# Earlier pick-0 one-hots, matrix exponential links beside the expert tiles, and rotations that wait for them

**Trace summary.** One profiled execution on the slowest core, in us unless ns is written; L12 is line 12 of the kernel. 1 busy time (PEld: TensorE's weight loads), 2 busy tenths in 40 slices (PEclk: granted clock), 3 DMA queues, 4 the chain that ended last, 5 costly groups with the idle time before them and its releaser, 6 DMA issues.

```text
span 409.0 us, 6984 instructions
## 1 busy us (share of the span) xinstructions
PE 301.0 (74%) x2375; PEld 238.0 (58%) x2375; DVE 297.4 (73%) x611; ACT 248.7 (61%) x394; POOL 273.6 (67%) x297
## 2 busy tenths in 40 slices
PE   1374689877776769669798978899999999982000
PEld 0152358766555658557466855688888888871000
DVE  3896952996399858999535559988988888951047
ACT  3288355866477678449535664998878878750000
POOL 6017683769668986467854897736777777777850
PEclk9996978989898698889899998999999999996555
DMA  8969420005200151000132112544548786211263
GB/s 181 165 144 236 115 83 2 2 2 156 81 4 2 45 169 29 6 2 13 19 81 67 22 28 45 106 128 96 149 103 107 153 107 107 100 53 52 66 179 103
DMA packets 29074, 33.84 MB, mean 83 GB/s; under 512 B 5936, under 2 KB 21793, under 8 KB 29040
## 3 DMA queue, kind: packets, MB, share of 16 engines
q1 hardware_dynamic: 25198, 25.50, 24.2%
q0 software_dynamic: 3840, 7.90, 11.8%
q10 hardware_dynamic: 2, 0.00, 0.0%
HBM read 17.04 MB, written 6.06 MB: 56 GB/s over the span
## 4 chain that ended last, share of the span: by engine, by line
PE 16%; DVE 16%; POOL 15%; issue 8%; DMA 6%; SPq 3%; ACT 2%; DVEq 0%; POOLq 0%; ACTq 0%
POOL expert_rows L623 10%; DMA expert_rows<-yo,rt_room 4%; POOL xt L565 4%; DVE nm L1615 2%; DVE ot L1685 2%; DMA hidl<-expert_rows 1%; PE ps L809 1%; PE ps L857 1%; SPq L311 1%; DVE back L1913 1%; DVE xs L1919 1%; PE ps L988 1%; SPq L296 1%; DVE qk L1592 1%; PE ps L810 1%
## 5 line engine op out<-in xcount | busy, mean ns | idle before, releaser
L583 POOL TENSOR_TENSOR p<-pe,p 128x512 f16<-128x512 f32 x64 | 75.5, 1191 | 36.2 <-ACT pe L1295 25.4
L623 POOL DMA_INDIRECT expert_rows<-yo,rt_room x60 | 60.1, 1001 | 25.1 <-issue 15.2
L565 POOL DMA_INDIRECT xt<-z_rows,rt_room x60 | 58.9, 982 | 16.8 <-issue 15.4
L1615 DVE TENSOR_REDUCE nm<-ps 128x4 f32<-128x512 f32 x64 | 42.4, 686 | 27.0 <-PE ps L721 26.6
L1295 ACT ACTIVATE pe<-ps,small 128x512 f32<-128x512 f32 x64 | 44.1, 689 | 24.4 <-PE ps L747 24.1
L718 PE MATMUL ps<-bs,identh 128*128 128x512 bf16 x64 | 29.6, 462 | 20.6 <-DVE nm L1615 13.2
L1295 ACT ACTIVATE p<-ps,small 128x512 f16<-128x512 f32 x64 | 44.2, 690 | 0.0
L1893 DVE TENSOR_TENSOR hidl<-ps,hidh 128x1024 fp32r<-128x1024 f32 x30 | 36.5, 1219 | 7.8 <-ACT hidh L1367 7.8
L742 PE MATMUL ps<-idr,bt_r 128*128 128x256 f32 x128 | 35.7, 363 | 5.6 <-DMA q_even<-mvz 3.3
L1364 ACT ACTIVATE ps<-ps,bias 128x512 f32<-128x512 f32 x60 | 37.4, 662 | 0.6 <-PE ps L1038 0.5
L1367 ACT ACTIVATE hidh<-ps 128x1024 fp32r<-128x1024 f32 x30 | 30.8, 1027 | 1.0
(11 more groups left out here) (327 smaller groups left out, 855.3 us busy)
## 6 DMA issues: line engine op xcount, KB each, us to landing
wr<-in_w_cat SPq DMA_DIRECT2D x15, 512.0 KB, 4.0
k<-ks SPq DMA_DIRECT2D x18, 128.0 KB, 2.4
q_even<-qz SPq DMA_DIRECT2D x6, 256.0 KB, 4.2
q_odd<-qz SPq DMA_DIRECT2D x6, 256.0 KB, 5.7
q_even<-qz SPq DMA_DIRECT2D x12, 128.0 KB, 2.3
q_odd<-qz SPq DMA_DIRECT2D x12, 128.0 KB, 2.5
back<-expert_rows SPq DMA_DIRECT2D x4, 258.0 KB, 4.6
hidl<-expert_rows SPq DMA_DIRECT2D x4, 258.0 KB, 5.5
```

The source lines that it names most:

```text
L565: nc.gpsimd.indirect_dma_start(xt[:, t % XRING, i, :], None, z_rows, bass.IndirectOffsetOnAxis(ap=from_row[:, m:m + 1], axis=0)).then_inc( ...
L583: nc.gpsimd.tensor_tensor(p2[:, n % 2, c], pe[:, n % 2, c], p1[:, n % 2, c], ALU.subtract).then_inc(s["p2_done"], 1)
L623: nc.gpsimd.indirect_dma_start(expert_rows, bass.IndirectOffsetOnAxis(ap=to_row[:, t * TB + i:t * TB + i + 1], axis=0), yo[:, t % YRING, i ...
L1615: V.tensor_reduce(nm[:, h % 2, 4 * g:4 * g + 4, i4], ps[:, g, :].rearrange("p (i c) -> p i c", c=P), AX.X, ALU.max, negate=True).then_inc( ...
```

**Starting point.**

- time, median of 3: 413.51 us (410.26 to 414.99)
- the profiled execution: 410.79 us, span 409.0 us
- TensorE busy: 301.0 us (74%)
- VectorE busy: 297.4 us (73%)
- ScalarE busy: 248.7 us (61%)
- GpSimd busy: 273.6 us (67%)
- mean granted TensorE clock: 0.891
- TensorE busy in 280 to 360 us: 80.0 of 80 us
- GpSimd busy in 280 to 360 us: 61.4 of 80 us, with about 0.3 us of issue between two indirect DMAs

**Computes.**

```python
x = L0_attn_x                                   # (4, 512, 128)
xn = _layernorm(x, axis=-1)
x = x + attention(xn) + ffn(xn)
...
# ffn(x):  (x: its input, E = 8 experts, K = 2 picks, DF = 512, NROT = 3)
xn = layernorm(x) * ln_g + ln_b
abel = gelu(xn @ abel_w + abel_b)
logits = xn @ gate_w_moe + gate_b_moe
tw, ti = jax.lax.top_k(logits, K)
tw = softmax(tw)
wdense = sum(tw[..., None] * onehot(ti), axis=2)
h = gelu(einsum('bsd,edf->besf', xn, w1) + b1)
eo = einsum('besf,efd->besd', h, w2) + b2
moe = einsum('besd,bse->bsd', eo, wdense)
rot = expm(gens[0])
for i in range(1, NROT):
    rot = rot @ expm(gens[i])
nonabel = moe @ rot
g = sigmoid(concatenate([abel, nonabel]) @ mix_w + mix_b)
return residual + abel * (1 - g) + nonabel * g
```

**Change tried.** The 4 one-hot rounds are split by pick, with a buffer of its own for each pick: rounds 0 and 1 (pick 0) move from batch 2 to pairs 4 and 5 of batch 1, rounds 2 and 3 are at pairs 0 and 1 of batch 2, and the rows of the slots are known at pair 3 rather than 5. Row gathers begin at pair 20 rather than 22, so that 18 rather than 16 are issued beside the attention. Of the 20 links, 5 stay in batch 3 (pairs 3 to 7) and 2 are put around the last values, 13 beside steps 0 to 4 of the expert tiles; their PSUM bank changes from 1 to 7 (links 0 to 6) and 6 (links 7 to 19). Tiles 0 to 5 are rotated and stored in steps 5 to 7, two in each, the others as before; the transposed outputs of the tiles (`yT`) get three more buffers.

```diff
@@ -161,8 +161,9 @@
-        offs = k_1[:, :, :].bitcast(f16).rearrange("p n c -> p (n c)")[:, 0:NPICK * NT * P].rearrange("p (j c) -> p j c", c=P)
-        blks = qk32_0[:, :, :].bitcast(f16).rearrange("p a c -> p (a c)")[:, 0:NPICK * NT * NSLOT_BLK].rearrange("p (j c) -> p j c", c=NSLOT_BLK)
+        halves = lambda a, n: a[:, 0:NT * n].rearrange("p (j c) -> p j c", c=n)
+        offs = [halves(win_t[:, S:3 * S].bitcast(f16), P), halves(k_1[:, :, :].bitcast(f16).rearrange("p n c -> p (n c)"), P)]
+        blks = [halves(lin_t[:, S:2 * S].bitcast(f16), NSLOT_BLK), halves(qk32_0[:, :, :].bitcast(f16).rearrange("p a c -> p (a c)"), NSLOT_BLK)]
         late = win_t[:, 3 * S:4 * S]
...
@@ -196,6 +197,7 @@
         ab = sg("ab", [P, 2, S], f32)
+        y_of = [yT[:, 0, :], yT[:, 1, :]] + [room[:, i * S:(i + 1) * S] for i in range(3)]
         imix = sg("imix", [P, ROW], f32)
...
@@ -259,8 +261,12 @@
         ROWS_AHEAD = TB * XRING
-        ROWS_AT = {22: (0,), 23: (1,)}
-        ROWS_AT.update({n: (2 * (n - 23), 2 * (n - 23) + 1) for n in range(24, 31)})
+        ROWS_AT = {20: (0,), 21: (1,), 22: (2,), 23: (3,)}
+        ROWS_AT.update({n: (2 * (n - 22), 2 * (n - 22) + 1) for n in range(24, 31)})
+        YLATE = len(y_of)
+        TURNED_AT = {u: (u - 2,) for u in range(8, NTILE + 2)}
+        TURNED_AT.update({5: (0, 1), 6: (2, 3), 7: (4, 5)})
+        EXPM_BESIDE, EXPM_TURN = 5, 7
         EXPM_STEPS = EXPM_DEGREE + 1 + 2 * EXPM_SQUARINGS + 3
...
@@ -630,9 +636,9 @@
             for u in range(NTILE + 2):
-                if u >= 2:
-                    expert_rows_out(u - 2, 0)
-                    expert_rows_out(u - 2, 1)
+                for t in TURNED_AT.get(u, ()):
+                    expert_rows_out(t, 0)
+                    expert_rows_out(t, 1)
                 if 1 <= u <= NTILE - XRING:
...
@@ -828,8 +834,8 @@
                     k, t = divmod(j, NT)
-                    last = mm(ps[:, 7, k * NSLOT_BLK:(k + 1) * NSLOT_BLK], offs[:, j, :], blks[:, j, :], start=(t == 0), stop=(t == NT - 1))
-                if c == ONE_HOTS - 1:
+                    last = mm(ps[:, 7, k * NSLOT_BLK:(k + 1) * NSLOT_BLK], offs[k][:, t, :], blks[k][:, t, :], start=(t == 0), stop=(t == NT - 1))
+                if c % 2:
                     last.then_inc(s["rank_ps"], 1)
...
@@ -845,23 +851,27 @@
                 gen = wm[:, M_GEN * P:(M_GEN + NG) * P].rearrange("p (i c) -> p i c", c=P)
-                o = ps[:, 1, 0:NG * P].rearrange("p (i c) -> p i c", c=P)
+                banks = [ps[:, 7 if n < EXPM_TURN else 6, 0:NG * P].rearrange("p (i c) -> p i c", c=P) for n in range(EXPM_STEPS)]
                 te.wait_ge(s["expm_seed"], 1)
-                te.wait_ge(s["max_taken"], 2 * NPAIR * NB)
+                te.wait_ge(s["negmaxT_done"], NHALF)
+                o = banks[0]
                 for i in range(NG):
...
                 k = 0
-                for _ in range(EXPM_DEGREE - 1):
+                for d in range(EXPM_DEGREE - 1):
+                    o = banks[1 + d]
                     for i in range(NG):
...
                     k += 1
+                o = banks[EXPM_DEGREE]
                 for i in range(NG):
...
                 for _ in range(EXPM_SQUARINGS):
+                    o = banks[EXPM_STEPS - 1]
                     for i in range(NG):
...
@@ -927,14 +937,16 @@
                             scores_for_max(h + 2, i4, g)
-                        if b == NB - 1 and p >= 1:
-                            expm_step()
                     n = b * NPAIR + p
...
                         te.wait_ge(s["logit_made"], 1)
+                    if b == 1 and p == 7:
+                        te.wait_ge(s["negmaxT_done"], 5)
+                        slots_inverted(0)
+                        slots_inverted(1)
                     if p != 1:
...
@@ -964,22 +976,20 @@
                             te.wait_ge(s["qk32_done"], 2 * (b + 2) + (1 if j == 0 else 2))
-                        if h + 1 == NHALF - 2:
-                            te.wait_ge(s["rank_taken"], 2)
+                        if h + 1 >= 5:
+                            te.wait_ge(s["rank_taken"], 2 if h + 1 == 5 else 3)
                         negmax_rows(h + 1)
...
                         ranks()
-                    if b == 2 and p == 3:
+                    if b == 2 and p == 2:
                         te.wait_ge(s["negmaxT_done"], 6)
-                        for c in range(ONE_HOTS - 1):
-                            slots_inverted(c)
-                    if b == 2 and p == 4:
-                        slots_inverted(ONE_HOTS - 1)
+                        slots_inverted(2)
+                        slots_inverted(3)
                     if b == NB - 1:
                         beside_last_batch(p)
-                        if p >= 1:
+                        if p >= NPAIR - EXPM_BESIDE:
                             expm_step()
...
@@ -1005,16 +1015,17 @@
                 gate(b, 2 + b)
+            expm_step()
             values(NB - 1, NPAIR - 1)
+            expm_step()
             te.wait_ge(s["lin_free"], LIN_STEPS * NB)
...
             x_turned(0)
-            te.wait_ge(s["ex_done"], EXPM_STEPS)
             gate_hidden(NB - 1, 1)
-            te.wait_ge(s["negmaxT_done"], NHALF)
+            te.wait_ge(s["ex_done"], EXPM_TURN)
             project(1, 7)
...
@@ -1036,6 +1047,8 @@
                         mm(o, wl[:, u % 2, w], xh[:, u % 2, :], start=False, stop=True).then_inc(s["h_ps"], 1)
+                    if 1 <= u <= 4:
+                        expm_step()
...
@@ -1072,16 +1085,17 @@
                 if t == 0 and j == 0:
-                    te.wait_ge(s["proj_added"], NB)
+                    te.wait_ge(s["ex_done"], EXPM_STEPS)
                 else:
...
                     c = slice((2 * j + i) * P, (2 * j + i + 1) * P)
-                    last = mm(ps[:, 6, i * ROW:(i + 1) * ROW], yT[:, t % 2, c], rr[:, :], start=True, stop=True)
+                    last = mm(ps[:, 6, i * ROW:(i + 1) * ROW], y_of[t % YLATE][:, c], rr[:, :], start=True, stop=True)
                 last.then_inc(s["rot_ps"], 1)
...
             for u in range(NTILE + 2):
+                turned = TURNED_AT.get(u, ())
                 if u + 1 < NTILE:
...
@@ -1091,12 +1105,19 @@
                     second_layer(u - 1)
-                if u >= 2:
-                    rotated(u - 2, 0)
+                for t in turned[:-1]:
+                    rotated(t, 0)
+                    rotated(t, 1)
+                for t in turned[-1:]:
+                    rotated(t, 0)
                 if 1 <= u < NTILE:
                     second_layer(u - 1)
-                if u >= 2:
-                    rotated(u - 2, 1)
+                if u == 0:
+                    te.wait_ge(s["proj_added"], NB)
+                if u <= 4:
+                    expm_step()
+                for t in turned[-1:]:
+                    rotated(t, 1)
                 if u < 3 * NB:
...
@@ -1250,6 +1271,8 @@
                         act.wait_ge(s["order_made"], 3)
+                    elif b == 1:
+                        act.wait_ge(s["rank_ps"], 2)
                     A(lin_t[:, b * S:(b + 1) * S], ps[:, 5, :], ACT.Copy).then_inc(s["lin_free"], 1)
...
@@ -1260,6 +1283,8 @@
                 act.wait_ge(s["oT_ps"], b + 1)
+                if b == 1:
+                    act.wait_ge(s["rank_ps"], 2)
                 src = ps[:, 5, :].rearrange("p (i a c) -> p i a c", a=2, c=BQ)
...
@@ -1578,27 +1603,34 @@
                     dve.wait_ge(s["order_made"], 5)
+                    dve.wait_ge(s["v3_done"], 3)
+                if c == ONE_HOTS // 2:
                     dve.wait_ge(s["st_ps"], 2 * 2 * NPAIR)
...
                 js = slice(8 * c, 8 * c + 8)
-                t0 = 8 * c % NT
+                k, t0 = divmod(8 * c, NT)
+                at = slice(t0, t0 + 8)
                 each = lambda a, n: a.rearrange("p (j c) -> p j c", c=1).broadcast_to((P, 8, n))
                 over_all = lambda a, n: a.rearrange("p (j c) -> p j c", j=1).broadcast_to((P, 8, n))
-                link(V.tensor_tensor(blks[:, js, :], over_all(iota_b, NSLOT_BLK), each(blk[:, js], NSLOT_BLK), ALU.is_equal))
-                V.tensor_tensor(offs[:, js, :], over_all(iota_r, P), each(off[:, js], P), ALU.is_equal)
-                V.tensor_tensor(blks[:, js, :], blks[:, js, :], each(r1[:, 5, t0:t0 + 8], NSLOT_BLK), ALU.mult).then_inc(s["one_hots_made"], 1)
+                link(V.tensor_tensor(blks[k][:, at, :], over_all(iota_b, NSLOT_BLK), each(blk[:, js], NSLOT_BLK), ALU.is_equal))
+                V.tensor_tensor(offs[k][:, at, :], over_all(iota_r, P), each(off[:, js], P), ALU.is_equal)
+                V.tensor_tensor(blks[k][:, at, :], blks[k][:, at, :], each(r1[:, 5, t0:t0 + 8], NSLOT_BLK), ALU.mult).then_inc(s["one_hots_made"], 1)
+
+            def first_rows():
+
+                dve.wait_ge(s["rank_ps"], 2)
+                V.tensor_copy(tok1, ps[:, 7, 0:NSLOT_BLK]).then_inc(s["rank_taken"], 1)
...
```

(53 more changed lines are left out.)

**After the run.** New time over old: 1.0112, so slower.

The changed kernel takes 417.41 us (median of 4, 415.91 to 418.0) against 412.86 us for the kernel before on the same chips: ratio 1.0112, 95% interval 1.007 to 1.0153, so 1.1% slower. On another chip the same two kernels gave 418.36 against 413.24 us, ratio 1.0105 (1.0026 to 1.0184). The profiled execution took 415.91 us, span 414.2 us.

What follows compares the result with a forecast made beforehand. GpSimd's DMA issues bound the end: first store at 274.7 - 10 + 23 + 10 - 4 = 294 us, then 72 issues, 92 us, ending at 386 against 385 before. Predicted 415 us, range 406 to 421.

Steps and rivals of the forecast that it cites:

- GpSimd's issues, not the expert matmuls, set the end: After the attention: GpSimd's 60 row stores and 24 gathers, 1.3 us each, run to 383.9 us; TensorE is through near 370.
- The first store comes in step 5 instead of step 2, and that costs: Expert tiles: the first row store waits for the whole exponential, three steps of about 7.6 us later, 23 us.
- absent rotations: Expert tiles before the first store: three rotations no longer done there return about 4 us.
- 13 links add about 10 us: Expert tiles: the exponential links moved there add about 10 us to TensorE before the first store.
- The expert stage starts 10 us earlier: Start of the expert tiles: the shorter attention brings it forward by about 10 us.
- The one-hots were to give 2 us: Attention batches 1 and 2: two VectorE rounds of 2.5 us or more move into batch 1's partial slack, 2 us net.
- Batch 3 was to give 7 to 10 us: Attention batch 3: without 13 links, pairs go from about 5.9 us to some 4.6 us, bound by GpSimd.

**Why the prediction was right, and which terms were off.**

The prediction said 415 us, 1.5 us over the 413.5 us that it took for before: a slight loss, in a range of 406 to 421. Measured were 417.4 against 412.9 us, 4.5 us or 1.1% over. The time lies in the range and the loss has the forecast sign, but it is about three times the forecast one: "slower by over 1%" had a chance of 0.32, less than the 0.41 of "within 1%". The account held: the attention gets shorter, and the gain is spent before the first row store, because the stores wait for the matrix exponential and the exponential now runs in the expert stage.

**The main cause.** The 13 links of the matrix exponentials that the change puts beside the expert tiles push the first row store back by 10 us, and GpSimd's indirect DMAs, which fill the time from the first store to the end, can't make it up. With these 13 links left out and all else of the change kept, the kernel took 408.6 us, 3.7 us under before; with them it was 4.5 us over before, and 5.1 us over on another chip. That is 8 to 9 us for the links, more than the attention gives back.

**"GpSimd's issues, not the expert matmuls, set the end": right, but narrowly.** From the first store (296.87 us) to 391.02 us GpSimd issued 72 DMAs at 1.31 us each, with no wait beyond its fixed 0.3 us. The prediction had 72 at 1.28 us. But TensorE is close behind: leaving out 12 gathers, 15.7 us of issues, shortened the stretch by 3.6 us only, since the last 8 stores can't start before the last second layer is done. The page's chain names TensorE with 43% of the span and GpSimd with 5%; it follows one of two chains that run nearly level, and its shares don't say how much the other would allow.

**"The first store comes in step 5 instead of step 2, and that costs": right.** The prediction put three steps of 7.6 us on the first store, took 4 us back for absent rotations, and had 12 gathers go ahead of the stores. That is 19 us later. The late rotations alone, on the kernel before, moved the first store from 13.1 to 31.9 us behind the start of the tiles (the first `hidl`, VectorE's first split of a hidden layer), 18.8 us, shortened the stretch of the stores from 109.2 to 93.2 us, and cost 2.0 us. On the changed kernel without the 13 links they cost 2.2 us. In the changed kernel it is the place in the program that holds the first rotation back, and no longer the exponential itself: the last copy of the last link ends at 292.7 us, and the first rotation, which stands behind the first layer of step 5, starts at 295.52 us.

**"13 links add about 10 us": right in size, wrong in kind, and so by luck.** The distance from the start of the tiles to the first store grew by 10.3 us (32.5 to 42.8, mean of two executions). The prediction took it for TensorE's own time. With the 13 links' products alone it grew by 6.3 us, with their VectorE copies alone by 2.7 us, and 1.3 us came only when each waited for the other. TensorE's time for the products counted for 4 us less than its own 10, and VectorE's copies in its queue, which the prediction put at nothing, made up for it.

**"The expert stage starts 10 us earlier": the term that was too large.** It was about 6 us. Executions differ by up to 3.6 us before the change touches anything (batch 1 starts at 105.2 to 108.9 us), so the distance from the start of batch 1 to that of the tiles is the better measure: 152.9 to 156.6 us in the three profiled kernels with all links in batch 3, 147.8 to 149.4 us in the eight with the changed attention, 6.6 us less in the mean. The changed kernel without the 13 links and with early rotations, whose tiles run as before, gained 5.9 us in time.

- The one-hots were to give 2 us. Moved alone, they gave 414.3 against 413.1 us, nothing that noise allows to tell. In the traces of the changed kernel and the kernel before batch 2 starts 6.2 us later (first subtraction at 159.8, not 153.6 us) and batch 3 at nearly the same time (195.7 and 195.6 us), so VectorE's work only changed its place.
- Batch 3 was to give 7 to 10 us, with GpSimd as its limit at 4.6 us a pair. That was right: from its first subtraction to the end of its last one it took 44.7 to 47.5 us with all links and 36.8 to 38.4 us (4.7 us a pair) without the 13.
- The gates and projections that follow took part of it back, which the prediction left out: 0.7 to 2.8 us. The same stretch took 19.7 to 19.8 us before, at a mean granted clock of 0.91, and 20.4 to 20.7 us at 0.83 or 22.4 to 22.5 us at 0.85 after. Ahead of it, in 220 to 230 us, TensorE had been 70 to 77% busy, instead of 90 to 92%. The two groups of four run the same instructions, so the 2 us between them are the clock's: six matmuls took 4.08 us in one and 2.74 us in the other. The Trainium skill ("TensorE: Matmul & The Clock Gate", section "HAM oscillation") tells of a kernel in which waits for DMA let the clock fall, and the matmuls behind each wait pay for it; that the matmuls behind a thinned-out stretch pay is what this trace shows too, with waits for other engines. No run changed TensorE's load alone, so that the missing links lowered the clock rests on all eight executions against all three; and one whole link stands in this stretch that was not there before, which may have part in the 0.7 to 0.9 us of the faster group.

**The sum.** Predicted: first store at 294 us (293.7 before rounding), last DMA issued by 386 us. Measured: 296.9 and 391.0 us. In this pair of executions the tiles start 7.7 us earlier instead of 10, and the first store comes 29.9 us later behind their start instead of 29, which makes 3.2 us; 72 issues at 1.31 instead of 1.28 us make 1.9 us. The differences between the runs, 5.9 us gained without the 13 links and with early rotations, 2.2 us lost by the late rotations and 8 to 9 us by the 13 links, lead to the 4.5 to 5.1 us of the whole.

**Still open.** Which of VectorE's neighbours of a link copy is the one held up was not isolated. Of the 5 us between executions at the start of the expert stage, up to 3.5 us stand already at the start of batch 1 and 2 us go with the clock behind batch 3; why the same program varies in either was not explained. Whether rotating one first layer earlier, as soon as the exponential is there, would win anything was not tried.

**What to carry to other kernels.**

Work moved out of a crowded stage has to be priced in the stage that receives it, on every engine, together with what waits for its result. Here the result released the first of 72 DMA issues that one engine makes back to back. Whatever delays that first issue moves the end, except for the issues that can be put ahead of it: the late rotations delayed it by 18.8 us and cost 2.0 us, as 12 gathers went ahead; the 13 links delayed it by 10.3 us and had nothing more to put ahead. Before cutting at the engine that seems to set the end, measure how far behind the next one stands: 15.7 us of issues removed gave 3.6.

**What the runs showed of the hardware.**

- An indirect DMA of 128 rows costs GpSimd 0.94 us (gather) or 0.97 us (store) and 0.3 us of pause, 1.31 us a piece in the mean with some longer ones.
- When work was taken off TensorE (70 to 77% busy in 10 us instead of 90 to 92%), its granted clock was lower in the stage behind: 0.83 to 0.85 in eight executions instead of 0.91 in three. Six matmuls of the gates (128x512 in float32) took 4.08 us in a run with the clock down and 2.74 us in a run of the same instructions with the clock up, and the stage 22.4 to 22.5 instead of 20.4 to 20.7 us.
- With VectorE 86% busy (34.38 of 40 us in 250 to 290 us without the links), some 6 to 7 us of copies that waited for nothing put the first store back by 2.7 us.
